# The residual add of a gated scan stage, moved from GpSimd to VectorE

## What was changed

GpSimd's loop is removed. VectorE gets a fourth operation for each item, behind the sum of L919: the same add, on the same views, with the same semaphore raised at its end. GpSimd keeps one memset in this stage.

```diff
         @block.gpsimd
         def _(pool):
             nc.gpsimd.memset(pad, 0.0)
-            for q in range(NC * B):
-                c, b = divmod(q, B)
-                pool.wait_ge(s["sum"], q + 1)
-                nc.gpsimd.tensor_tensor(row(lr(c), b), row(lr(c), b), row(m.xa[:, c, 0:XCOLS], b), ALU.add).then_inc(s["out"], 1)
...
+            def add_x(c, b, q):
+                dve.wait_ge(s["sum"], q + 1)
+                nc.vector.tensor_tensor(row(lr(c), b), row(lr(c), b), row(m.xa[:, c, 0:XCOLS], b), ALU.add).then_inc(s["out"], 1)
+
             items = [(c, b, c * B + b) for c in range(NC) for b in range(B)]
             log_scan(*items[0])
             for q, item in enumerate(items):
                 if q + 1 < len(items):
                     log_scan(*items[q + 1])
                 hidden_scan(*item)
+                add_x(*item)
```

## The computation

```python
forget_gate = jax.nn.sigmoid(jnp.einsum('bsd,hd->bsh', input_seq, W_f) + b_f)
input_gate = jax.nn.sigmoid(jnp.einsum('bsd,hd->bsh', input_seq, W_i) + b_i)
gate_sum = forget_gate + input_gate + EPS
forget_norm = forget_gate / gate_sum
input_norm = input_gate / gate_sum
candidate = jnp.einsum('bsd,hd->bsh', input_seq, W_h) + b_h
new_info = input_norm * candidate
log_ret = jnp.log(forget_norm + EPS)
log_cumprod = jnp.cumsum(log_ret, axis=1)
...
scaling = jnp.exp(log_cumprod[:, -1:, :] - padded[:, :-1, :])
hidden = jnp.cumsum(scaling * new_info, axis=1)
hidden = hidden + jnp.exp(log_cumprod) * initial_hidden[:, None, :]
...
x = x + _L0_cond_ref(x, cond_1024)
x = x + _L1_cond_ref(x, cond_1024, L1_cond_Wx, L1_cond_Wh, L1_cond_b)
x = x + _L2_cond_ref(x, cond_1024, L2_cond_W_f, L2_cond_b_f, L2_cond_W_i, L2_cond_b_i, L2_cond_W_h, L2_cond_b_h)
x = x + _L3_cond_ref(x, cond_1024, L3_cond_Wx, L3_cond_Wh, L3_cond_b)
```

## Where the time went without the edit

| what | value |
|---|---|
| time, median of 3 runs | 7875.28 us (7873.35 to 7877.06) |
| span of the profiled execution | 7874.4 us |
| VectorE busy | 5701.7 us, 72% |
| TensorE matmul busy | 5453.9 us, 69% |
| ScalarE busy | 2262.2 us, 29% |
| GpSimd busy | 1286.5 us, 16% |
| GpSimd's add of x, 16 times, first to last start | 4055.0 to 4241.6 us |

### One profiled run, no edit

The page is one execution under the profiler, slowest core; times in us unless marked ns, Lnnn a source line. Parts: engine busy times, 40 slices in busy tenths (PEclk is TensorE's granted clock), DMA queues, the critical chain, the costliest instruction groups (busy, mean ns, idle before and its releaser), DMA issues. The chain is left out here.

```text
span 7874.4 us, 410188 instructions
## 1 busy us (share of the span) xinstructions
PE 5453.9 (69%) x171584; PEld 4399.5 (56%) x171584; DVE 5701.7 (72%) x35464; ACT 2262.2 (29%) x12975; POOL 1286.5 (16%) x2888
## 2 busy tenths in 40 slices
PE   1677777777777777777731777777776676667666
PEld 1466666666666666666630555555555555555555
DVE  7677777777777777777778766766676666677776
ACT  4322222222222222222233222222222222222222
POOL 5112212212212212212223000000000000000000
PEclk5899999999999999999975999999999999999999
DMA  3000000000000000000011000000000000000001
GB/s 98 5 4 5 5 4 5 5 4 5 5 4 5 5 4 5 5 4 5 5 74 54 0 0 0 0 0 0 0 0 0 0 0 0 0 0 0 0 0 43
DMA packets 67286, 69.76 MB, mean 9 GB/s; under 512 B 8240, under 2 KB 56496, under 8 KB 66224
## 3 DMA queue, kind: packets, MB, share of 16 engines
q1 hardware_dynamic: 67248, 69.28, 2.6%
HBM read 44.60 MB, written 24.64 MB: 9 GB/s over the span
## 5 line engine op out<-in xcount | busy, mean ns | idle before, releaser
L470 PE MATMUL q_PA<-scratch,q_H 128*8 128x256 f16 (+1 forms) x32768 | 1257.7, 274 | 1059.9 <-DVE q_H L726 1059.9
L470 PE MATMUL p_PA<-scratch,p_H 128*8 128x256 f16 (+1 forms) x32768 | 1265.8, 275 | 873.7 <-DVE p_H L726 871.2
L470 PEld LDWEIGHTS q_PA<-scratch,q_H 128*8 128x8 f16 (+1 forms) x32768 | 646.9, 90 | 1488.4 <-DVE q_H L726 1347.7
L470 PEld LDWEIGHTS p_PA<-scratch,p_H 128*8 128x8 f16 (+1 forms) x32768 | 662.0, 90 | 1249.9 <-DVE p_H L726 1101.4
L470 PE MATMUL p_PB<-scratch,p_H 128*8 128x256 f16 (+1 forms) x32768 | 1262.1, 275 | 0.0
L470 PE MATMUL q_PB<-scratch,q_H 128*8 128x256 f16 (+1 forms) x32768 | 1249.5, 273 | 0.0
L700 DVE STREAM_TRANSPOSE q_GT<-q_PA 128x192 f32<-128x192 f32 (+1 forms) x2048 | 526.3, 295 | 743.1 <-PE q_PA L470 743.1
L700 DVE STREAM_TRANSPOSE p_GT<-p_PA 128x192 f32<-128x192 f32 (+1 forms) x2048 | 526.4, 296 | 663.7 <-PE p_PA L470 663.7
L470 PEld LDWEIGHTS p_PB<-scratch,p_H 128*8 128x8 f16 (+1 forms) x32768 | 839.0, 92 | 65.6
L470 PEld LDWEIGHTS q_PB<-scratch,q_H 128*8 128x8 f16 (+1 forms) x32768 | 834.1, 92 | 60.3
L593 ACT ACTIVATE p_GBA<-p_PREA 128x24 f32<-128x24 f32 x1024 | 195.7, 191 | 1924.5 <-DVE p_PREA L705 1924.5
(11 more groups left out here) (245 smaller groups left out, 9780.5 us busy)
## 6 DMA issues: line engine op xcount, KB each, us to landing
kept<-p_NORM SPq DMA_DIRECT2D x124, 128.0 KB, 1.8
scratch<-in_x_dram SPq DMA_DIRECT2D x8, 1024.0 KB, 5.4
out_dram<-xa SPq DMA_DIRECT2D x16, 512.0 KB, 6.1
scratch<-kept SPq DMA_DIRECT2D x4, 1984.0 KB, 8.1
xb<-kept SPq DMA_DIRECT2D x3, 1984.0 KB, 21.5
xb<-in_L_cond_Wx_dram SPq DMA_DIRECT2D x8, 384.0 KB, 6.7
xb<-in_L_cond_Wh_dram SPq DMA_DIRECT2D x8, 384.0 KB, 6.9
xa<-in_L_cond_Wx_dram SPq DMA_DIRECT2D x8, 384.0 KB, 5.9
```

The source lines that it names most:

```text
L470: last = nc.tensor.matmul(half.banks[buf][Q * j:Q * j + rows, 0:GA * Q], H[:, u, k, 0:rows], w16[:, part, k, j, half_cols(half)], start=False,
```

## A guess before measuring

The prediction took VectorE to bound the stage, its scans losing time to GpSimd's adds. 62.4 us go and 32.8 us come, a net of 29.6 us off, giving 7845.5 us, range 7839 to 7853.

## Timing with the edit

The kernel needs nearly the same time, 0.36% less.

| | median | range | ratio to the kernel before (95% interval) |
|---|---|---|---|
| kernel before | 7875.28 us | 7873.35 to 7877.06 | |
| changed kernel | 7845.64 us | 7844.6 to 7853.07 | 0.9964 (0.9952 to 0.9977) |
| changed kernel, a second time, before at 7869.99 | 7841.85 us | 7839.38 to 7848.49 | 0.9965 (0.9953 to 0.9978) |

The first two medians are of five executions each; the second time it was six of the changed kernel and ten of the kernel before. The change takes 29.6 us off, 28.1 the second time, and the profiled execution went from 7874.4 to 7843.8 us. On the page, VectorE's busy time fell although it has 16 operations more (5701.7 to 5675.2 us), and GpSimd's fell by 66 us.

What follows compares the result with a forecast made beforehand.

Steps and rivals of the forecast that it cites:

- VectorE bounds the stage, and still would: VectorE fills the 12.53 us item with four operations, almost no waits; relieved, it still has more work than the exponentials need.
- the log scan of 6.15 us is the add's 4.03 us and then a scan of its own: Log scan starting with GpSimd's add: its 6.15 us is about the add's 4.03 and then its own scan.
- What goes, 62.4 us: 14 log scans shrink from 6.15 to 2.24 us (54.7), last stretched scan loses 3.7, last add of 4.03 leaves the tail.
- 2.24 us for an undisturbed scan: First two log scans, with GpSimd idle, take 4.47 us together, 2.24 each; taken as the length log scans shrink to.
- What comes, 32.8 us: 16 adds on VectorE, about 2.05 us each with waits, judged from two-input operations of 1.95 and 2.04 us.
- the 10.7 that the prediction had: VectorE's work for each item after the change: some 10.7 us, more than the exponentials need.
- the stage lost 31.9 us and not 29.6: Net gain in this stage: 29.6 us, all reaching the kernel's end because stages run one behind the other.
- the weight loads still land in time: Weight loads, released by the same item counts, have less time to hide but were expected to have landed still.
- The strongest way to the other side: Scans slow for another cause, such as ScalarE's traffic, stay 6.15 us: 32.8 come, 4.03 go, 7904 us; slower by over 0.2%: 0.02.

## Review

### Why the prediction was right

The prediction was 7845.5 us and the time is 7845.64, from 7875.28. The main cause is shown: GpSimd's add of x held VectorE up for nearly as long as it ran. The stage (from the first log scan to the first instruction behind the gated scan) took 204.4 us before and 172.5 with the change. With the add left out altogether it took 142.6 us: 61.8 us for 16 adds that ran 66.2 us in all and seemed to run beside VectorE; on VectorE the same adds lengthen the stage by 29.9 us. The change swaps the one for the other.

Point by point:

- That VectorE bounds the stage, and still would: right. In the changed kernel it waits 2.6 us just ahead of the first log scan and 2.4 us ahead of the first multiply, and next to nothing in the loop; ScalarE waits for it, 89.8 us in all.
- That the log scan of 6.15 us is the add's 4.03 us and then a scan of its own: right. All 16 log scans are at 2.29 us in the mean after. That the scan's length isn't due to ScalarE is shown by the run without the add, where the scans take 2.29 us, and by the trace of before, where ScalarE stood idle for 8.60 us, all through the scan of 6.15. What the two engines meet at is shown by one edit: with the scans' constant input moved from SBUF to PSUM and GpSimd's add untouched, the scan beside it takes 2.29 us and the kernel 7843.65 instead of 7875.16 us.
- What goes, 62.4 us (14 log scans and one hidden scan back to their own length, and the last add off the stage's end): the run without the add gives 61.8 us in the stage. By terms: 14 x (6.15 - 2.29) = 54.0, 6.01 - 2.29 = 3.7, and the last 4.03, 61.8 us. The prediction had 2.24 us for an undisturbed scan, half of a row of two scans that overlap; one alone has 2.29.
- What comes, 32.8 us (16 adds on VectorE at 2.05 us each): they have durations of 32.0 us, but they lengthen the stage by 172.5 - 142.6 = 29.9 us. This is the term that was mis-sized. Without any add the next log scan, which waits for the sum ahead of it, starts 2.15 us after that sum's start (4062.41 to 4064.56). With VectorE's add between the two it is 3.95 us (4061.52 to 4065.47), 1.8 us more for an add of 1.95. The scan doesn't need the add's result, and its row begins 0.09 us before the add's row ends, where the scan without an add begins 0.11 us behind the sum's end. Durations add up to more than the path. From one item to the next it is 10.5 us, not the 10.7 that the prediction had.
- So the stage lost 31.9 us and not 29.6. That the whole time moved by 29.6 all the same is luck: in the two profiled executions the code behind the stage, which the change doesn't touch, took 3.25 us more, and the code ahead of it 1.9 us less. When both kernels were timed again, 28.1 us went. The longer stretch behind the stage may not be chance, since a second profile of the changed kernel has it too (3631.6 us; 3631.7 in the first, 3628.5 before, 3627.0 to 3630.7 in the other versions). No run shows what it comes from.
- That the weight loads still land in time: the stage's end comes 0.3 us behind the last add as before, and behind it VectorE waits 2.6 us in all for weights, where it waited 3.1 before.
- The strongest way to the other side, scans that stay at 6.15 us for another cause, with 7904 us: ruled out by the same runs and the same row.

In sizes between, the cost goes by the length of GpSimd's work: with half of each add on either engine the kernel took 7860.72 us, about halfway between all adds on GpSimd (7875.28) and all on VectorE (7845.64). And who waits is settled by who starts first. With the halves the scan came 0.15 us ahead, ran in 2.26 us, and GpSimd's half add took 4.02 us where it takes 2.11 undisturbed. In the kernel before, the add came 0.02 us ahead of the scan, and the scan waited.

The Trainium skill, page "SBUF — State Buffer", section "Who interferes with whom", states that VectorE and GpSimd share a pair of ports to SBUF, that an instruction of VectorE with two SBUF inputs contends with one of GpSimd that reads SBUF but not with one that only writes, and that the one which issues first has it for the whole instruction while the other blocks. The runs agree at each point: 6.15 against 2.29 us for the scan with two SBUF inputs, 2.29 us with one of them in PSUM; no growth of scans beside a GpSimd that only writes (2.26 us), and 4.93 instead of 1.99 us for the multiply beside one that reads a single input.

The change isn't the best answer to what it found. Leaving the adds on GpSimd, with the scans' ones in PSUM and both scans placed beside the add, hides 14 of the 16 adds in full: the last but one meets an operation with two SBUF inputs (3.71 instead of 2.05 us), and the last has nothing beside it. With the last one on VectorE the kernel takes 7817.45 us, 0.9925 of before. The order alone, with the ones in SBUF, brought nothing (0.9998).

### What to carry to other kernels

Work that GpSimd does beside VectorE isn't free because it stands on another engine: compare one shape's duration with and without GpSimd beside it, and if it grows by about the other's length, add both to one path. Then the work belongs on the faster engine (2.0 against 4.03 us here), or beside operations that read only one input from SBUF (the copy named below is an exception); a constant that is read as a tensor can be moved to PSUM for that, where it fills one column of a tensor of 512 here. When summing a chain from a timeline, take the differences of starts rather than the durations: rows that don't need each other's results overlap by about 0.1 us here.

### What the runs showed of the hardware that I had not expected

- A single column of SBUF, read again and again as a scan's first input, counts as an input from SBUF: replacing it by a column of PSUM took the scan beside GpSimd's add from 6.15 to 2.29 us. The scan alone is no slower with it (2.29 us both ways).
- A lead of 0.02 us (GpSimd's add ahead of the log scan, before) or 0.15 us (the log scan ahead of a half add) decides who waits. A row's duration includes the time that the instruction stood, on GpSimd too: an add of 4.03 us shows as 5.94, and a half add of 2.11 as 4.02.
- A VectorE copy of 128x128 numbers with one input took 1.95 instead of 0.20 us beside a GpSimd memset, and ended with it, while operations with two SBUF inputs passed such a memset unharmed (2.04 us for the multiply). Beside GpSimd's add it took 1.88. The same section of the Trainium skill's "SBUF — State Buffer" says that copies can enter a mode that takes both ports, and that this mode contends with GpSimd. The row fits that; no run here shows in which mode the copy ran.
